# First mixture of experts: 127 blocks of 128 rows in place of 79 blocks of 256

### What does this kernel compute?

```python
def _L0_ffn_ref(hidden_tensor, Wr, br, W1, W2, Ws1, Ws2):
    ...
    idx, w = _route(xf, Wr, br)
    gate = jnp.zeros((T, E), w.dtype).at[jnp.arange(T)[:, None], idx].add(w)

    def step(acc, ew):
        w1, w2, g = ew
        h = jnp.square(jax.nn.relu(xf @ w1.T)) @ w2.T
        return (acc + g[:, None] * h, None)
    acc, _ = jax.lax.scan(step, jnp.zeros_like(xf), (W1, W2, gate.T))
    ...
    shared = jnp.square(jax.nn.relu(hidden_tensor @ Ws1.T)) @ Ws2.T
    return shared + moe_out
```

### What does the change do?

Blocks have 128 rows, and there are 127 of them. Each is sent by one indirect DMA. The loop over blocks is written out for every engine. VectorE copies hT where ScalarE did. The destination is stored in the row as an integer, and GpSimd reads it from the loaded row. There are 10 buffers for h (6 before) and 6 for y, each half as large. A load waits until the rows of its buffer's last block have landed in y_rows; before, it waited until y had been computed. The padding of each expert is 128 rows instead of 256. The two tables of blocks have 127 entries, worked out 24 at a time.

The lines of the new block stage are shown without the old ones, which stand in the kernel above.

```diff
-BLOCKS0 = (K0 * T - E0) // SLOTS + E0
-RANGE0 = T + SLOTS
+BLOCKS0 = (K0 * T - E0) // P + E0
+RANGE0 = T + P
...
-        above = prod[:, :, :, :].rearrange("p q k e -> p (q k e)")[:, 0:8 * E0].rearrange("p (e i) -> p e i", i=8)
+        above = prod[:, :, :, :].rearrange("p q k e -> p (q k e)")[:, 0:T // P * E0].rearrange("p (e i) -> p e i", i=T // P)
...
-            at = eng.value_load(pad_row[0:1, e:e + 1], min_val=0, max_val=SPARE0 - SLOTS)
-            eng.dma_start(h_rows[bass.ds(at, SLOTS), :], a["b_pad"]).then_inc(padded, 16)
+            at = eng.value_load(pad_row[0:1, e:e + 1], min_val=0, max_val=SPARE0 - P)
+            eng.dma_start(h_rows[bass.ds(at, P), :], a["b_pad"]).then_inc(padded, 16)
...
-                    nc.scalar.copy(rows[q][:, :, D:D + 2], marks[:, n, :, :]).then_inc(rows_ready, 1)
+                    nc.scalar.copy(rows[q][:, :, D], marks[:, n, :]).then_inc(rows_ready, 1)
+                    nc.scalar.copy(rows[q][:, :, D + 1].bitcast(U32), ids[:, n, :]).then_inc(rows_ready, 1)
...
-                v.wait_ge(ids_in, 16)
-                link(nv.tensor_copy(marks[:, :, :, 1], ids[:, :, :]))
...
+    N, RING, OUTS = BLOCKS0, 10, 6
     with ExitStack() as ctx:
+        def sb(n, shape):
+            return ctx.enter_context(nc.sbuf_tensor(f"{name}_{n}", shape, F32))
 
         def sem(n):
             return c.sem(f"{name}_{n}")
 
         wb = [sb(f"w{i}", [P, WC0 + D]) for i in range(3)]
+        hs = [sb(f"h{i}", [P, HW0]) for i in range(RING)]
+        hT = [sb(f"hT{i}", [P, KT, P]) for i in range(2)]
+        relu, act = [sb(f"relu{i}", [P, P]) for i in range(2)], [sb(f"act{i}", [P, P]) for i in range(2)]
+        ys = [sb(f"y{i}", [P, D]) for i in range(OUTS)]
+        h_in, y_sent = [sem(f"h_in{i}") for i in range(RING)], [sem(f"y_sent{i}") for i in range(OUTS)]
+        tr_done, hT_ready, w_ready, up_done, relu_ready, act_ready, down_done, y_ready = (
+            sem(n) for n in ("tr", "hT", "w", "up", "relu", "act", "down", "y"))
         tr, ph, py = c.bank[0:2], c.bank[2:4], c.bank[4:6]
         block = nc.Block()
         with block:
             @block.sync
             def _(sp):
+                for n in range(N):
+                    at = sp.value_load(block_start[0:1, n:n + 1], min_val=0, max_val=SPARE0)
+                    if n >= RING:
+                        sp.wait_ge(y_sent[(n - RING) % OUTS], 16 * ((n - RING) // OUTS + 1))
+                    sp.dma_start(hs[n % RING][:, :], h_rows[bass.ds(at, P), :]).then_inc(h_in[n % RING], 16)
 
             @block.tensor
             def _(pe):
+                def turn(n):
+                    pe.wait_ge(h_in[n % RING], 16 * (n // RING + 1))
+                    if n > 1:
                         pe.wait_ge(hT_ready, n - 1)
                     for k in range(KT):
+                        mm = nc.tensor.transpose(tr[n % 2][:, k * P:(k + 1) * P], hs[n % RING][:, k * P:(k + 1) * P], c.ident[:, :])
                     mm.then_inc(tr_done, 1)
 
+                def up(n):
                     pe.wait_ge(hT_ready, n + 1)
                     pe.wait_ge(w_ready, n + 1)
+                    if n > 1:
                         pe.wait_ge(act_ready, n - 1)
                     for k in range(KT):
+                        mm = nc.tensor.matmul(ph[n % 2][:, 0:P], wb[n % 3][:, k * M0:(k + 1) * M0], hT[n % 2][:, k, :],
                                               start=(k == 0), stop=(k == KT - 1))
                     mm.then_inc(up_done, 1)
 
+                def down(n):
                     pe.wait_ge(act_ready, n + 1)
+                    if n > 1:
                         pe.wait_ge(y_ready, n - 1)
+                    nc.tensor.matmul(py[n % 2][:, 0:D], act[n % 2][:, :], wb[n % 3][:, WC0:], start=True, stop=True).then_inc(down_done, 1)
+
+                turn(0)
+                turn(1)
+                up(0)
+                turn(2)
+                for n in range(N):
+                    if n + 1 < N:
+                        up(n + 1)
+                    if n + 3 < N:
+                        turn(n + 3)
+                    down(n)
 
             @block.scalar
             def _(a):
+                def choose(n):
+                    expert = a.value_load(block_expert[0:1, n:n + 1], min_val=0, max_val=E0 - 1)
+                    if n > 2:
+                        a.wait_ge(down_done, n - 2)
+                    nc.scalar.copy(wb[n % 3][:, :], weights0[:, bass.ds(expert, 1), :].rearrange("p a n -> p (a n)")).then_inc(w_ready, 1)
+
+                def rectify(n):
+                    a.wait_ge(up_done, n + 1)
+                    nc.scalar.activation(relu[n % 2][:, :], ph[n % 2][:, 0:P], ACT.Relu).then_inc(relu_ready, 1)
+
+                choose(0)
+                choose(1)
+                rectify(0)
+                choose(2)
+                for n in range(N):
+                    if n + 1 < N:
+                        rectify(n + 1)
+                    if n + 3 < N:
+                        choose(n + 3)
 
             @block.vector
             def _(v):
                 nv = nc.vector
 
+                def keep_hT(n):
+                    v.wait_ge(tr_done, n + 1)
+                    if n > 1:
+                        v.wait_ge(up_done, n - 1)
+                    nv.tensor_copy(hT[n % 2][:, :, :], tr[n % 2][:, 0:KT * P].rearrange("p (k s) -> p k s", k=KT)).then_inc(hT_ready, 1)
+
+                def square(n):
+                    v.wait_ge(relu_ready, n + 1)
+                    if n > 1:
+                        v.wait_ge(down_done, n - 1)
+                    nv.scalar_tensor_tensor(out=act[n % 2][:, :], in0=ph[n % 2][:, 0:P], scalar=0.0, in1=relu[n % 2][:, :],
                                             op0=ALU.max, op1=ALU.mult).then_inc(act_ready, 1)
 
+                def keep_y(n):
+                    v.wait_ge(down_done, n + 1)
+                    if n >= OUTS:
+                        v.wait_ge(y_sent[n % OUTS], 16 * (n // OUTS))
+                    nv.tensor_scalar(ys[n % OUTS][:, :], py[n % 2][:, 0:D], hs[n % RING][:, D:D + 1], None, ALU.mult).then_inc(y_ready, 1)
+
+                keep_hT(0)
+                keep_hT(1)
+                square(0)
+                keep_hT(2)
+                for n in range(N):
+                    if n + 1 < N:
+                        square(n + 1)
+                    if n + 3 < N:
+                        keep_hT(n + 3)
+                    keep_y(n)
 
             @block.gpsimd
             def _(g):
+                for n in range(N):
                     g.wait_ge(y_ready, n + 1)
+                    g.indirect_dma_start(y_rows[:, :], bass.IndirectOffsetOnAxis(ap=hs[n % RING][:, D + 1:D + 2].bitcast(U32), axis=0),
+                                         ys[n % OUTS][:, :], None, bounds_check=T * K0 - 1, oob_is_err=False).then_inc(y_sent[n % OUTS], 16)
+                for i in range(OUTS):
+                    g.wait_ge(y_sent[i], 16 * ((N - 1 - i) // OUTS + 1))
...
-    b_pad = np.zeros((SLOTS, HW0), np.float32)
-    b_pad[:, D + 1] = T * K0 + np.arange(SLOTS)
+    b_pad = np.zeros((P, HW0), np.float32)
+    b_pad[:, D + 1] = (T * K0 + np.arange(P)).astype(np.uint32).view(np.float32)
```

More of the change, by code:

```diff
@@ L1118, in output_and_dispatch @@
         x_ve, x_negated, root, offset = (sb(n, [P, NT]) for n in ("x_ve", "x_negated", "root", "offset"))
-        marks = sb("marks", [P, NT, K0, 2])
+        marks = sb("marks", [P, NT, K0])
         ids = sb("ids", [P, NT, K0])
@@ L1128, in output_and_dispatch @@
         base, posf, slot = sb("base", [P, NQ, E0]), sb("posf", [P, NQ, K0]), sb("slot", [P, NT, K0], U32)
-        first_row, thr = sb("first_row", [P, E0]), sb("thr", [P, 8])
+        first_row, thr = sb("first_row", [P, E0]), sb("thr", [P, T // P])
         nb, off, pad_f, pad_row = sb("nb", [P, E0]), [sb(f"off{i}", [P, E0]) for i in range(2)], sb("pad_f", [P, E0]), sb("pad_row", [P, E0], I32)
@@ L1162, in _ @@
                 sp.dma_start(shared_w[:, :, :], a["b_w"][E0:E0 + 2].rearrange("e p n -> p e n")).then_inc(shared_in, 16)
-                sp.dma_start(h_rows[SPARE0:SPARE0 + SLOTS, :], a["b_pad"]).then_inc(padded, 16)
+                sp.dma_start(h_rows[SPARE0:SPARE0 + P, :], a["b_pad"]).then_inc(padded, 16)
                 for b in range(B):
@@ L1348, in _ @@
                 s_.wait_ge(cleared, 1 + NQ)
+                s_.wait_ge(ids_in, 16)
                 normalise_x(1)
@@ L1386, in scatter @@
                         g.wait_ge(pos_ready, b + 1)
-                    g.wait_ge(rows_ready, 2 * n + 2)
+                    g.wait_ge(rows_ready, 3 * n + 3)
                     for k in range(K0):
@@ L1490, in choices @@
                     link(nv.tensor_tensor(val[:, :, :], val[:, :, :], den[:, 0, :].unsqueeze(2).to_broadcast([P, NQ, K0]), ALU.mult))
-                    nv.tensor_scalar(marks[:, tiles, :, 0], val[:, :, :], SCALE0, None, ALU.mult).then_inc(marked, 1)
```

(97 more changed lines are left out.)

### What does the profiler show before the change?

One profiled execution on the slowest core, in us unless ns is written; L12 is line 12 of the kernel. 1 busy time (PEld: TensorE's weight loads), 2 busy tenths in 40 slices (PEclk: granted clock), 3 DMA queues, 4 the chain that ended last, 5 costly groups with the idle time before them and its releaser, 6 DMA issues. The chain is left out here.

```text
span 2293.2 us, 38722 instructions
## 1 busy us (share of the span) xinstructions
PE 1778.8 (78%) x11186; PEld 1339.9 (58%) x11186; DVE 1446.0 (63%) x3103; ACT 1098.5 (48%) x2502; POOL 882.6 (38%) x980
## 2 busy tenths in 40 slices
PE   5799865329983268998588699999979849999970
PEld 2455443227772143333466567777769849999970
DVE  5567355714444758883778477777755358888855
ACT  1166533316662215884100067777755347777740
POOL 2134316737775610001255477777741410000015
PEclk9789767659997587998799899999999869999995
DMA  4423123456664354662244512232337154565523
GB/s 129 138 73 86 27 98 111 165 193 178 180 180 156 118 189 121 186 179 75 85 116 120 174 64 102 91 114 91 112 128 236 63 228 187 215 227 199 202 88 97
DMA packets 155388, 316.60 MB, mean 138 GB/s; under 512 B 22975, under 2 KB 83911, under 8 KB 149648
## 3 DMA queue, kind: packets, MB, share of 16 engines
q1 hardware_dynamic: 136064, 272.43, 35.9%
q0 software_dynamic: 15264, 34.00, 4.2%
q10 hardware_dynamic: 3968, 9.05, 1.3%
HBM read 200.69 MB, written 130.42 MB: 144 GB/s over the span
## 5 line engine op out<-in xcount | busy, mean ns | idle before, releaser
L565 POOL TENSOR_SCALAR d_att_probs<-d_att_probs,d_att_rinv 128x128 f32<-128x128 f32 (+3 forms) x256 | 276.4, 1085 | 115.8 <-DVE d_att_rinv L576 114.8
L463 PE MATMUL wide<-d_att_k,d_att_q 128*128 128x128 f32 (+3 forms) x512 | 182.3, 439 | 16.0 <-DMA d_att_k<-k_dram 16.0
L2461 PE MATMUL wide<-e_moe_hT_high,e_moe_w_high 128*128 128x256 f32 x644 | 183.1, 284 | 11.5 <-DVE e_moe_w_low L2531 11.5
L516 ACT ACTIVATE d_att_probs<-wide,d_att_nmax 128x128 f32<-128x128 f32 (+3 forms) x256 | 136.4, 533 | 112.3 <-DVE d_att_nmax L571 112.3
L1743 POOL DMA_INDIRECT y_rows<-b_moe_y,b_moe_dest x158 | 155.6, 985 | 73.6 <-issue 34.7
L2594 POOL DMA_INDIRECT e_out_got<-y_slots,e_pos x32 | 32.0, 1000 | 392.7 <-PEq L2588 383.5
L2461 PE MATMUL wide<-e_moe_hT_high,e_moe_w_low 128*128 128x256 f32 x644 | 183.0, 284 | 0.0
L2461 PE MATMUL wide<-e_moe_hT_low,e_moe_w_high 128*128 128x256 f32 x644 | 183.0, 284 | 0.0
L935 DVE TENSOR_REDUCE c_att_rmax<-wide 128x2 f32<-128x1024 f32 x128 | 152.6, 1221 | 22.7 <-PE wide L710 22.1
L2531 DVE TENSOR_TENSOR e_moe_w_low<-e_moe_w,e_moe_w_high 128x768 fp32r<-128x768 f32 x161 | 151.4, 955 | 19.3 <-ACT e_moe_w_high L2491 16.7
L849 ACT ACTIVATE c_att_probs<-bank 128x512 f32<-128x512 f32 x256 | 135.1, 597 | 43.3 <-PE bank L751 43.1
(11 more groups left out here) (413 smaller groups left out, 5400.9 us busy)
## 6 DMA issues: line engine op xcount, KB each, us to landing
e_moe_w<-in_e_w SPq DMA_DIRECT2D x23, 2688.0 KB, 9.7
b_moe_h<-h_rows SPq DMA_DIRECT2D x79, 264.0 KB, 2.9
h_slots<-c_att_zero SPq DMA_DIRECT2D x16, 1280.0 KB, 6.0
q_dram<-d_in_rot SPq DMA_DIRECT2D x64, 256.0 KB, 3.5
d_att_q<-q_dram SPq DMA_DIRECT2D x16, 1024.0 KB, 5.1
o_dram<-d_att_o SPq DMA_DIRECT2D x64, 256.0 KB, 2.0
d_out_oT<-o_dram SPq DMA_DIRECT2D x32, 512.0 KB, 5.7
b_out_got<-y_rows SPq DMA_DIRECT2D x16, 768.0 KB, 6.0
```

Of the source, the lines that this page charges most:

```text
L463: nc.tensor.matmul(stile[qt], qs[s][:, u, qt * P:(qt + 1) * P], ks[s][:, 0, 0:w], start=True, stop=False)
L516: nc.scalar.activation(probs[j % 2][:, qt, 0:width[qt]], stile[qt], ACT.Exp, bias=nmax[:, j, qt:qt + 1], accum_out=rsum[:, j, qt:qt + 1]). ...
L565: g.tensor_scalar(tile, tile, rinv[:, j, qt:qt + 1], None, ALU.mult).then_inc(scaled, 1)
L2461: mm = nc.tensor.matmul(ph[f % 4][:, i * SLOTS:(i + 1) * SLOTS], up[x][:, k, i, f * P:(f + 1) * P], hT[s][y][:, k, :], start=(n == 0), sto ...
```

### How long did it take before?

| | us |
|---|---|
| median of three runs | 2297.33 (2293.14 to 2299.01) |
| profiled execution, its own time | 2294.93 |
| its span | 2293.2 |
| last scatter of the dispatch stage starts | 490.73 |
| first load of the block stage | 504.45 |
| first and last scatter of the block stage start | 517.2, 720.0 |
| first load of the combine stage | 726.46 |

### What did the forecast say?

The prediction took GpSimd's scatters to pace the block stage, with four engines close afterwards and ScalarE tightest. 34 us saved there less 4 lost in the dispatch stage gave about 30 us: 2267 us, range 2253 to 2287.

### Did it help?

Faster: a run takes 1.8% less time than it did.

| | before | after |
|---|---|---|
| median, us | 2296.35 (4 runs, 2293.14 to 2299.01) | 2255.98 (4 runs, 2248.83 to 2256.90) |
| ratio | 1 | 0.9818, 95% interval 0.9801 to 0.9834 |
| span of the profiled execution | 2293.2 | 2247.1 |
| start of the tables of blocks | 444.08 | 440.02 |
| last scatter of the dispatch stage starts | 490.73 | 494.50 |

The kernel became 40 us faster. From its first load to the first load of the combine stage, the block stage fell from 222.0 to 180.4 us, by 41.6. From the start of the tables to the first load of the block stage the time grew from 60.4 to 66.3 us, by 5.9.

A forecast was written before the change was run, and what follows sets the result against it.

The forecast's parts named there:

- The main cause: Block stage: GpSimd sets the pace, one scatter every 1.29 us; 127 scatters take 163 us, 40 us less.
- The pace of a block: Block stage: ScalarE tightest at 1.27 us before any wait; with four engines close, 1.33 us for a block, 169 us.
- The way to a slower kernel: Block stage: ScalarE in series or unfed TensorE stream needs 1.65 us a block, 210 us; kernel 2308 us; slower: 0.05.
- both steps on ScalarE: Block stage: ScalarE's weight copy 0.62, idle with register load 0.37, relu 0.28, together 1.27 us; in series, 1.65 us.
- TensorE and VectorE: Block stage, per block: TensorE 1.15 to 1.25 us; VectorE 1.05 to 1.15 us, with y falling from 0.68 to about 0.4.
- The block stage's saving: Block stage: 34 us saved instead of 40, as a block takes 1.33 us.
- The dispatch stage: Tables take about 9 us more on VectorE, delaying square, fills and last scatter by 9 us; 4 us finally lost.
- The padding step: End of dispatch stage: padding DMAs, 13 in 16.7 us, are half as large and no longer end the stage.
- The sum: Whole kernel: 34 us saved in the block stage less 4 lost in dispatch, about 30 us: 2267 us.

### Why was the prediction right, and where its reasons were not?

**The main cause.** GpSimd sets the length of the block stage by the number of scatters that it issues, at 1.29 us each, and the change cut them from 158 to 127. From the first to the last they took 202.8 us before and 167.4 us after. With 31 scatters added to the changed kernel that move no row, they took 202.8 us again, and the kernel 2288.3 us against 2256.0. With those 31 back, the smaller blocks, the written-out loops and the deeper buffers left only 8.3 us of the gain (2288.3 against 2296.6). The prediction named this cause and gave 2267 us; 2255.98 were measured, inside its range of 2253 to 2287 but near its lower end: 30 us of gain were forecast and 40.4 measured.

**The pace of a block: right number, wrong reason.** It forecast 1.33 us for a block, because ScalarE would be the tightest at 1.27 us before any wait. 1.329 were measured, and that agreement is luck: with 16 buffers for h instead of 10 it was 1.298 and TensorE's waits for h fell from 18.8 to 0.8 us, while ScalarE did the same work. The 0.04 us were loads released too late, since a load waits for a landing. ScalarE was not close: behind a late load, a block took TensorE 1.10 us and VectorE and ScalarE 1.10 to 1.22. Of the 1.27 us that were added up for ScalarE, 0.37 was idle time which the profile puts down to a wait for TensorE and which the prediction took for a register load. The prediction did mention that loads now wait for landings, but gave that no price.

**The way to a slower kernel.** It was ScalarE in series at 1.65 us a block, or a written-out stream of TensorE that can't be fed. With hT back on ScalarE the kernel took 2254.3 us, no more than with hT on VectorE (2256.0), and a block with the copy of hT and a register load in it went through ScalarE in 1.18 us. In the changed kernel the idle time before TensorE's weight loads that no wait explains was 1.9 us from 530 to 660 us, so its stream was fed. The mistake common to both steps on ScalarE is this: durations of neighbouring instructions were added up as if an engine did one after the other. In the trace a relu shown with 0.27 us is followed 0.17 us later by the next instruction. The Trainium skill, "Perfetto Trace Analysis", section "Optimizing Scalar/DVE Operations", says the same: the shown latency holds a part in which the write is acknowledged, and that part overlaps the next instruction. The trace agrees.

**TensorE and VectorE.** TensorE was put at 1.15 to 1.25 us for a block, and took 1.10 where it caught up. It forecast VectorE's y at about 0.4 us; 0.476 were measured. GpSimd's pace hid both.

**The block stage's saving.** It forecast 34 us; 41.6 were measured, 35.4 between the scatters and 6.2 at the stage's two ends, a term that it left out: the first scatter comes 3.8 us sooner after the first load, and the end after the last scatter is 2.4 us shorter. Those 2.4 us are GpSimd's DRAIN, the instruction with which it ends the stage: 3.97 us before, 1.60 after, and 4.30 with the 31 empty scatters added.

**The dispatch stage.** It forecast 9 us more for the tables, which held: 27.4 us from their start to the shared expert's square behind them, against 19.0 (8.4 more). It forecast the last scatter 9 us later; against the start of the tables it came 7.8 us later. It forecast 4 us lost in the end, for the padding DMAs would be half as large and no longer end the stage; 5.9 were lost. The padding step was wrong: 13 of them took 15.71 us at half the bytes, against 16.70 us, and they ended the stage in neither kernel. SyncE was through with its wait for the padding at 498.3 us before and 500.5 us after, while GpSimd ended its DRAIN, 7.91 us long both times, at 503.5 and 505.3 us. What came back of the 7.8 us is 1.9: the last scatter landed 2.7 us after its start instead of 4.6, with the DMA engines less busy (for 0.67 of the two us after that start, and for 0.84 before the change); that the smaller padding made this difference is likely and not shown. With the squares moved ahead of the tables the padding was issued by 478 us, the stage still ended 11.6 us after its last scatter, and the kernel took 2245.8 us, 10.2 us less. So the tables' delay is there, by the way that was named, and the loss larger than its size.

**The sum.** 41.6 less 5.9 is 35.7 us, where the medians differ by 40.4 and the two profiled executions by 46.1: that of the changed kernel is the fastest of its four runs. Of the 10.4 us that the traces have beyond 35.7, 4.1 lie ahead of the tables and 6.3 behind the block stage. From the first load behind the combine stage to the end, where the code is the same, the kernel before took 1511.4 us, and the changed kernel and the four variants of it 1504.9 to 1507.5. 3.8 us of the difference are in the attention stage there (189.3 us against 185.5), in which TensorE was granted 0.95 of full clock in the kernel before and 0.97 in the kernel after. There is one trace of the kernel before, so whether that is a consequence of the change was not settled, nor how much of the 40.4 us it explains. The first attention stage ended at 276.6 us in the trace after and at 282.2 before, but variants with the same code there ended at 277.0 and at 283.6 to 284.0, so this is not put down to the change.

### What carries over to other kernels?

Where GpSimd issues indirect DMAs one behind the other and the other engines keep up, count the issues: they went out one every 1.29 us in the block stage, full or empty, and a tiling that wastes fewer rows pays by the issues that it drops. Read an engine's pace from start to start, in a stretch where it catches up, and not from a sum of durations. When a finer tiling makes a table longer, look for what stands behind the table on its engine; moving it ahead of the table was worth 10 us.

### What had not been expected

GpSimd's DRAIN at the end of a stage is on the path, though its only line in the kernel is the `with block:` of the stage. It took 7.91 us behind the 96 scatters of the dispatch stage in all six kernels, and in the block stage 1.60 us behind 127 scatters and about 4 us behind 158. It starts when the last scatter has landed. What sets its length was not tested.

The padding DMAs that ScalarE issues started one every 1.35 us with 256 rows each and one every 1.27 us with 128 rows each (16.70 and 15.71 us from the start of the first to the end of the last of 13), so their pace hardly depended on their bytes. While VectorE worked on the tables, GpSimd's scatters were shown with 1.67 us instead of 0.96:

```profile
449.61 1.68 POOL L1391 DMA_INDIRECT h_rows<-b_in_rows,b_in_slot  x1 [0.30 <-issue]
```

In the block stage they kept 0.985 us with VectorE busy for 118.5 of 150 us, each of its instructions reading a matmul bank there.
